# A gated mixture-of-experts block on one core: the opening chunk in another order, and the loads of x moved in SP's queue

## The chip, the core and the metric

The kernel runs on one core of a Trainium2 chip. The metric is the device time of one execution in microseconds (us). The core has a matrix engine (TensorE, PE in the rows; its weight loads are PEld), a vector engine (VectorE, DVE), a scalar engine (ScalarE, ACT), a general engine (GpSimd, POOL), and SP, which here does nothing but issue DMAs. Each engine works through its own list of instructions in order and waits at semaphores.

## The reference

x has 32 sequences of 128 positions with 128 features. Each position has one of 32 context matrices. The feed-forward part has a shared expert and 15 routed ones, of which each token takes its three likeliest.

```python
x = x + tanh(g_xattn[0]) * einsum('bsd,sod->bso', layernorm(x), ctx_1024[itok])
xt = layernorm(x)                                   # 4096 tokens, 128 features
shared = relu(xt @ sW1 + sb1) @ sW2 + sb2
probs = softmax(xt @ router_W + router_b)
top_p, top_i = top_k(probs, 3)                      # cw: top_p at top_i, 0 elsewhere
h = relu(einsum('nd,edh->neh', xt, eW1) + eb1)
routed = einsum('ned,ne->nd', einsum('neh,ehd->ned', h, eW2) + eb2, cw)
x = x + tanh(g_ffn[0]) * (shared + routed)
```

## The kernel before

**Chunks and steps.** The work is cut into 8 chunks (c = 0 to 7) of 16 positions, which is 512 tokens. In each chunk there are 16 steps (u = 0 to 15): u = 0 is the shared expert, u = 1 to 15 are the routed ones. fp32 products are made of parts: each operand is split into a high and a low part, and three matmuls give one product. `first(c, u)` makes z, the hidden layer of step u, with three matmuls of 512 columns (lines 584 to 586). VectorE's `scale` takes z, adds the bias, applies the relu and multiplies with the gate, all in one operation, which gives t (line 1130, semaphore t_ready); ScalarE copies its high part t_hi (867), and GpSimd (417) or, in a few steps, VectorE (1139) subtracts to get t_lo. `second(c, u)` adds the second layer into y_bank with three more matmuls (611 to 613). TensorE's list holds first(c, u) and then second(c, u - 5), so an expert's t has five steps to get ready. z has four banks, t eight slots. The steps at which VectorE makes t_lo are in `dve_lo`.

**The work for the next chunks** hangs on the steps by tables (`plan`), in which each stage has a step: layernorm 1 (`stats1`, `means1` on VectorE, `rsqrt1` on GpSimd, `norm1` on ScalarE), a transpose, the cross matmuls with the context matrices (`cross`, 503), the sum and layernorm 2, again transposed (523), the router's matmuls (544), softmax and top three on VectorE (`shift_logits`, `top_three`, `sum_exps`, `gates`, ending with gates_done, line 1103), and the transpose of the gates (`transpose_gates`, 560). From chunk 2 on, stats1 of chunk c + 3 stands at step 3 of chunk c, means1 and rsqrt1 at step 4, gates of chunk c + 1 at step 7, and the transpose of the gates at step 9. Chunk 0's first layernorms and router are written out by hand ahead of the loop, with `keep_awake`, transposes of the identity that nobody reads, where TensorE would be idle.

**The gates** must lie in every partition. ScalarE copies the transposed gates to SBUF, SP writes them to DRAM (`write_gates`) and reads them back with one row per expert broadcast to 128 partitions (`spread_gates`), in five groups of 2, 2, 4, 3 and 4 experts (0.5, 0.5, 1, 0.75 and 1 MB). A group of the next chunk overwrites that of this one, so each waits for t_ready of its last expert. For chunk 0 the gates of the first four experts are spread by TensorE instead (`spread_directly`, 626), a matmul with a selector, and copied by ScalarE. The offsets, that is the second layer's bias and the part of the first layer's bias that the relu form leaves out, are made once by TensorE from the raw weights (`offsets`, 662 and 665), split and transposed, and added with one matmul per chunk (`offsets_of`, 637).

**SP's queue** holds, in order: the loads of the context, x and the weights, `gather(c)` (16 DMAs that fetch the context matrix of each position), `load_x(c)` (4 DMAs of 64 KB), the gates' writes and spreads, and the stores. The last four chunks of x share their memory with the raw weights, so they are loaded late. The loop over chunks was written as follows:

```python
for c in range(NCHUNK):
    if 0 < c and c + 3 < NCHUNK:
        gather(c + 3, range(0, POS // 2))
    if c > 0:
        store(c - 1)
    if c + 1 < NCHUNK:
        write_gates(c + 1)
        spread_gates(c + 1, range(0, len(GROUP) - 1))
    if c + 3 < NCHUNK:
        gather(c + 3, range(POS // 2 if c > 0 else 0, POS))
    if c + 1 < NCHUNK:
        spread_gates(c + 1, range(len(GROUP) - 1, len(GROUP)))
    if c == 0:
        for later in range(X_EARLY + 1, NCHUNK):
            load_x(sp, later)
```

X_EARLY is 4: load_x(4) stands ahead of the loop, load_x(5), (6) and (7) at the end of its first pass.

## Time and profile before

| | us |
|---|---|
| three runs | 263.38, 257.39, 258.44; median 258.44 |
| profiled execution | 257.55 |
| its span, first to last instruction | 255.8 |
| TensorE busy in it | 238.1 |
| VectorE / GpSimd / ScalarE busy | 185.1 / 165.7 / 138.8 |

Busy times are those of the one profiled execution. TensorE's matmuls overlap their successors a little, so a matmul's own duration (about 0.40 us for 512 columns) is longer than the distance to the next one's start. In the rows, a name in brackets with an arrow is the idle time just before the instruction and what ended it. TensorE's clock has two levels, 2.4 GHz (1.0 in a row's PEclk) and 1.2 GHz (0.5).

### The profile page before, as it was taken

How to read it: one execution, taken by the hardware profiler on the slowest of the kernel's cores; microseconds unless marked ns; L12 is line 12 of the kernel's file. 1: busy time of each engine (PE TensorE's matmuls, PEld its weight loads, DVE VectorE, ACT ScalarE, POOL GpSimd, SP SyncE). 2: the span in 40 equal slices, each digit the busy share in tenths (PEclk: the TensorE clock that was granted, in tenths of full speed). 3: DMA queues.
4: the chain of work that ended last, by engine and by line, in shares of the span. 5: the costliest groups of instructions: out<-in, count | busy, mean ns of one | idle time of the engine just before them, and what ended most of it. 6: DMA issues, size and time to landing. Idle time of an engine off the chain costs nothing.

```text
span 255.8 us, 4813 instructions
## 1 busy us (share of the span) xinstructions
PE 238.1 (93%) x1349; PEld 189.7 (74%) x1349; DVE 185.1 (72%) x526; ACT 138.8 (54%) x264; POOL 165.7 (65%) x182
## 2 busy tenths in 40 slices
PE   7777896999989996999999999999999999999992
PEld 7755663788768885878887887788778888887881
DVE  3577489667677865896799778977797688745561
ACT  2265675555663784246844684387527653554431
POOL 2226389945985776559674967587648865797840
PEclk9998897999999999999999999999999999999997
DMA  6993279306975299318931794179306911690101
GB/s 187 287 309 93 81 275 314 104 19 220 335 261 141 78 318 374 92 47 316 375 90 47 269 377 137 33 224 368 127 9 166 424 64 32 215 410 8 41 1 41
DMA packets 30540, 46.73 MB, mean 183 GB/s; under 512 B 4377, under 2 KB 23098, under 8 KB 28466
## 3 DMA queue, kind: packets, MB, share of 16 engines
q1 hardware_dynamic: 29936, 46.17, 54.1%
q10 hardware_dynamic: 578, 0.26, 0.5%
q8 instruction: 11, 0.18, 0.3%
q14 instruction: 15, 0.12, 0.1%
HBM read 36.73 MB, written 2.34 MB: 153 GB/s over the span
## 4 chain that ended last, share of the span: by engine, by line
PE 79%; DVE 6%; POOL 4%; DMA 3%; issue 3%; ACT 2%; SPq 1%; DVEq 0%; POOLq 0%; ACTq 0%
PE z L584 11%; PE y_bank L611 11%; PE y_bank L612 11%; PE y_bank L613 11%; PE z L586 11%; PE z L585 11%; DMA gates_all<-in_ctx 3%; PE att_bank L503 3%; PE flip_bank L467 1%; PE att_bank L560 1%; DVE t_all L1130 1%; PE small_bank L665 1%; PE small_bank L646 1%; POOL t_lo L417 1%; PE small_bank L546 1%
## 5 line engine op out<-in xcount | busy, mean ns | idle before, releaser
L417 POOL TENSOR_TENSOR t_lo<-t_all,t_hi 128x512 fp32r<-128x512 f32 x99 | 129.9, 1324 | 52.3 <-ACT t_hi L867 51.7
L867 ACT ACTIVATE t_hi<-t_all 128x512 fp32r<-128x512 f32 x128 | 78.9, 627 | 76.0 <-DVE t_all L1130 74.7
L1130 DVE SCALAR_TENSOR_TENSOR t_all<-z,neg_b1T,gates_all 128x512 f32<-128x512 f32 x120 | 87.8, 744 | 31.4 <-PE z L586 23.9
L584 PE MATMUL z<-x_hi,w_hi 128*128 128x512 f32 x126 | 53.7, 426 | 0.0
L611 PE MATMUL y_bank<-t_hi,w_hi 128*128 128x512 f32 x128 | 51.2, 400 | 2.4 <-POOL t_lo L417 2.2
L613 PE MATMUL y_bank<-t_lo,w_hi 128*128 128x512 f32 x128 | 51.0, 398 | 0.0
L612 PE MATMUL y_bank<-t_hi,w_lo 128*128 128x512 f32 x128 | 50.9, 398 | 0.0
L586 PE MATMUL z<-x_hi,w_lo 128*128 128x512 f32 x126 | 50.3, 399 | 0.0
L585 PE MATMUL z<-x_lo,w_hi 128*128 128x512 f32 x126 | 50.1, 397 | 0.0
L1139 DVE TENSOR_TENSOR t_lo<-t_all,t_hi 128x512 fp32r<-128x512 f32 x29 | 24.8, 856 | 9.1 <-ACT t_hi L867 9.1
L611 PEld LDWEIGHTS y_bank<-t_hi,w_hi 128*128 128x128 f32 x128 | 24.3, 190 | 8.7 <-ACT t_hi L867 2.6
L613 PEld LDWEIGHTS y_bank<-t_lo,w_hi 128*128 128x128 f32 x128 | 24.2, 189 | 5.7
L584 PEld LDWEIGHTS z<-x_hi,w_hi 128*128 128x128 f32 x126 | 24.2, 192 | 5.7 <-issue 1.2
L612 PEld LDWEIGHTS y_bank<-t_hi,w_lo 128*128 128x128 f32 x128 | 24.3, 190 | 5.6
L586 PEld LDWEIGHTS z<-x_hi,w_lo 128*128 128x128 f32 x126 | 24.0, 191 | 5.7
L585 PEld LDWEIGHTS z<-x_lo,w_hi 128*128 128x128 f32 x126 | 24.3, 193 | 4.0
L770 ACT ACTIVATE xn<-x_sb,shift,rstd 128x128 f32<-128x128 f32 x28 | 12.2, 483 | 5.1 <-POOL shift L398 5.1
L758 ACT ACTIVATE xn<-x_sb,shift,rstd 128x128 f32<-128x128 f32 x28 | 12.1, 482 | 1.6 <-POOL shift L376 1.5
L1043 DVE TENSOR_TENSOR x_lo<-flip_bank,x_hi 128x512 fp32r<-128x512 f32 x7 | 4.8, 690 | 7.6 <-ACT x_hi L799 7.6
L503 PE MATMUL att_bank<-ctx_of_pos,xnT 128*32 128x128 f32 x224 | 7.6, 275 | 2.1 <-issue 2.1
L369 POOL TENSOR_TENSOR rstd<-var_eps,minus_half 128x4 f32<-128x4 f32 x8 | 8.8, 1100 | 0.7
L503 PEld LDWEIGHTS att_bank<-ctx_of_pos,xnT 128*32 128x32 f32 x224 | 5.7, 109 | 4.4 <-issue 3.3
(149 smaller groups left out, 266.3 us busy)
## 6 DMA issues: line engine op xcount, KB each, us to landing
gates_all<-gates_scratch SPq DMA_DIRECT2D x16, 1024.0 KB, 7.2
ctx_of_pos<-ctxT SPq DMA_DIRECT2D x112, 64.0 KB, 3.6
gates_all<-gates_scratch SPq DMA_DIRECT2D x14, 512.0 KB, 4.9
gates_all<-gates_scratch SPq DMA_DIRECT2D x8, 768.0 KB, 8.9
gates_all<-in_ctx SPq DMA_DIRECT2D x4, 512.0 KB, 6.6
x_sb<-in_x SPq DMA_DIRECT2D x30, 64.0 KB, 3.2
out_dram<-out_sb SPq DMA_DIRECT2D x28, 64.0 KB, 1.7
x_sb<-in_L_ffn_eW SPq DMA_DIRECT2D x1, 512.0 KB, 5.3
```

Source lines behind the costliest of these rows:

```text
L417: pool.tensor_tensor(t_lo[n][:, :], t[n], t_hi[n][:, :].bitcast(F32), ALU.subtract).then_inc(t_lo_made_pool, 1)
L503: mm = nc.tensor.matmul(att_bank[32 * q:32 * q + 32, i * D:(i + 1) * D], xnT[:, i, 32 * q:32 * q + 32], ctx_of_pos[c % 2][:, TILES * q + i ...
L584: nc.tensor.matmul(zu, w1_hi[:, u, :], x2_hi[p][:, :], start=True, stop=False)
L585: nc.tensor.matmul(zu, w1_hi[:, u, :], x2_lo[p][:, :], start=False, stop=False)
L586: nc.tensor.matmul(zu, w1_lo[:, u, :], x2_hi[p][:, :], start=False, stop=True).then_inc(z_done, 1)
L611: nc.tensor.matmul(y_bank[:, :], w2_hi[:, u, :], t_hi[n][:, :], start=c == 0 and u == 0, stop=False)
L612: nc.tensor.matmul(y_bank[:, :], w2_lo[:, u, :], t_hi[n][:, :], start=False, stop=False)
L613: mm = nc.tensor.matmul(y_bank[:, :], w2_hi[:, u, :], t_lo[n][:, :], start=False, stop=ends)
L770: last = nc.scalar.activation(xn2[:, i, :], x_sb[:, c * TILES + i, :], ACT.Identity, bias=shift2[:, i:i + 1], scale=rstd2[:, i:i + 1])
L867: nc.scalar.activation(t_hi[n][:, :], t[n], ACT.Copy).then_inc(t_hi_made, 1)
L1130: nc.vector.scalar_tensor_tensor(t[n], z[u % Z_BANKS][:, :], neg_b1T[:, u:u + 1], gates_all[:, u - 1, :], ALU.max, ALU.mult).then_inc(t_re ...
L1139: nc.vector.tensor_tensor(t_lo[n][:, :], t[n], t_hi[n][:, :].bitcast(F32), ALU.subtract).then_inc(t_lo_made_dve, 1)
```

## The change

**The opening.** VectorE scales 10 of the 16 context matrices of chunk 0 and ScalarE 6 (12 and 4 before). The router's weights are split on VectorE while it waits for GpSimd; layernorm 1 of chunk 1 goes behind layernorm 2 of chunk 0, and on GpSimd behind the first two pieces of w1_lo. first(0, 4) stands ahead of the transposes of the gates. The four direct spreads stand in a row, each in a bank of its own (small_bank, y_bank, att_bank, flip_bank), the second one copied by VectorE, the others by ScalarE; the gates go to att_bank and cross(1) to small_bank for it. `keep_awake` has other counts.

**Chunk 0.** The offsets are made in steps 6 to 9 (4, 4, 4 and 3 experts) in att_bank, split at step 10, transposed and copied at step 11, and added for chunk 0 at its step 14; before, that was steps 11 to 13, 15, and steps 0, 2 and 4 of chunk 1. VectorE also makes t_lo of step 3. The high parts of w2's first two pieces are made by ScalarE before the softmax.

**SP.** write_gates(0) goes ahead of load_x(2), gather(2) ahead of load_x(3). In the pass of chunk 1 gather(4) is issued whole at its head and store(0) behind the first four spreads. load_x(5), (6) and (7) stand at the end of the passes of chunks 1, 2 and 3.

The core of the diff:

```diff
@@ dve_lo
-        return [0, 5] if c == 0 else [11, 13, 15] if c == LAST else [1, 5, 9, 13]
+        return [0, 3, 5] if c == 0 else [11, 13, 15] if c == LAST else [1, 5, 9, 13]
@@ banks
-        direct_bank = [flip_bank, small_bank]
+        direct_bank = [small_bank, y_bank, att_bank, flip_bank]
-            return small_bank if c == 0 else flip_bank if c == 1 else att_bank
+            return flip_bank if c == 1 else att_bank
+        def cross_bank(c):
+            return small_bank if c == 1 else att_bank
@@ SP
             gather(1)
+            write_gates(0)
             load_x(sp, 2)
-            write_gates(0)
...
             spread_gates(0, range(DIRECT, len(GROUP)))
+            gather(2)
             load_x(sp, 3)
-            gather(2)
...
                 if 0 < c and c + 3 < NCHUNK:
-                    gather(c + 3, range(0, POS // 2))
-                if c > 0:
+                    gather(c + 3, range(0, POS if c == 1 else GATHER_FIRST))
+                if c > 1:
                     store(c - 1)
                 if c + 1 < NCHUNK:
                     write_gates(c + 1)
                     spread_gates(c + 1, range(0, len(GROUP) - 1))
-                if c + 3 < NCHUNK:
-                    gather(c + 3, range(POS // 2 if c > 0 else 0, POS))
+                if c == 1:
+                    store(0)
+                if c != 1 and c + 3 < NCHUNK:
+                    gather(c + 3, range(GATHER_FIRST if c > 0 else 0, POS))
                 if c + 1 < NCHUNK:
                     spread_gates(c + 1, range(len(GROUP) - 1, len(GROUP)))
-                if c == 0:
-                    for later in range(X_EARLY + 1, NCHUNK):
-                        load_x(sp, later)
+                if 0 < c and X_EARLY + c < NCHUNK:
+                    load_x(sp, X_EARLY + c)
@@ GpSimd
             pool.wait_ge(first_normed, 2)
+            for n in range(0, 2):
+                lo_w1(n)
             rsqrt1(1)
-            for n in range(0, 4):
+            for n in range(2, 4):
                 lo_w1(n)
@@ TensorE
             first(0, 2)
             first(0, 3)
+            first(0, 4)
+            keep_awake(4, y_bank)
+            transpose_gates(0)
             transpose_xn(1)
-            transpose_gates(0)
-            first(0, 4)
-            spread_directly(0)
-            spread_directly(1)
+            keep_awake(3, y_bank)
+            for e in range(4):
+                spread_directly(e)
             cross(1)
...
-                    if c == 0 and 11 <= u <= 13:
-                        offsets(range(5 * (u - 11), 5 * (u - 10)))
-                    if c == 0 and u == 5:
-                        second(0, 0)
-                        spread_directly(2)
-                    if c == 0 and u == 6:
-                        spread_directly(3)
...
+                    if c == 0 and 6 <= u <= 9:
+                        offsets(range(4 * (u - 6), min(4 * (u - 5), E)))
@@ ScalarE
             hi_w1(8, 16)
-            norm1(1, 0)
-            norm1(1, 1)
+            hi_w2(0, 4)
+            hi_w2(4, 8)
             exps(0)
             shared_t(0)
             hi_t(0, 0)
+            norm1(1, 0)
+            norm1(1, 1)
+            copy_gates(0)
+            act.wait_ge(ctx_transposed, CTX_BANKS)
+            copy_spread(0)
             copy_xnT(1)
-            hi_w2(0, 4)
-            copy_gates(0)
-            copy_spread(1)
-            hi_w2(4, 8)
+            copy_spread(2)
+            copy_spread(3)
@@ VectorE
-                    if c == 0 and u == 15:
+                    if c == 0 and u == 10:
                         split_offsets()
-                    if c == 1 and u == 2:
+                    if c == 0 and u == 11:
                         copy_offsets()
```

TensorE's list around the direct spreads of chunk 0, before (626 is a spread, 503 the cross matmuls of chunk 1, 584 to 586 are a first, 611 to 613 a second):

```order
35 L584 MATMUL z<-x_hi,w_hi 128x512
36 L585 MATMUL z<-x_lo,w_hi 128x512
37 L586 MATMUL z<-x_hi,w_lo 128x512
38 L626 MATMUL flip_bank<-gatesT_parts,selector 128x512
39 L626 MATMUL small_bank<-gatesT_parts,selector 128x512
40 L503 MATMUL att_bank<-ctx_of_pos,xnT 32x128 x16
```

The same place after:

```order
37 L690 MATMUL y_bank<-ident 128x128 x4
38 L571 MATMUL att_bank<-ident,gates_tok 112x128 x4
39 L476 MATMUL flip_bank<-ident,xn 128x128 x4
40 L690 MATMUL y_bank<-ident 128x128 x3
41 L639 MATMUL small_bank<-gatesT_parts,selector 128x512
42 L639 MATMUL y_bank<-gatesT_parts,selector 128x512
43 L639 MATMUL att_bank<-gatesT_parts,selector 128x512
44 L639 MATMUL flip_bank<-gatesT_parts,selector 128x512
45 L514 MATMUL small_bank<-ctx_of_pos,xnT 32x128 x16
```

The first(0, 4) that stood ahead of the spreads now stands ahead of the transposes (571 gates, 476 xn), and the third and fourth spread have come up from steps 5 and 6.

VectorE's list at steps 3 to 5 of chunk 0, before (1130 is scale, 1029 and 1036 are layernorm 2 of chunk 1, 1145 is w1_lo):

```order
65 L1130 SCALAR_TENSOR_TENSOR t_all<-z,neg_b1T,gates_all 128x512
66 L1029 BN_STATS bn<-x_sb 128x6 x2
67 L1036 BN_AGGR mean_var<-bn 128x2 x4
68 L1130 SCALAR_TENSOR_TENSOR t_all<-z,neg_b1T,gates_all 128x512
69 L1145 TENSOR_TENSOR w_lo<-x_sb,w_hi 128x512
70 L1130 SCALAR_TENSOR_TENSOR t_all<-z,neg_b1T,gates_all 128x512
```

And after:

```order
64 L1142 SCALAR_TENSOR_TENSOR t_all<-z,neg_b1T,gates_all 128x512
65 L1041 BN_STATS bn<-x_sb 128x6 x2
66 L1048 BN_AGGR mean_var<-bn 128x2 x4
67 L1142 SCALAR_TENSOR_TENSOR t_all<-z,neg_b1T,gates_all 128x512
68 L1151 TENSOR_TENSOR t_lo<-t_all,t_hi 128x512
69 L1157 TENSOR_TENSOR w_lo<-x_sb,w_hi 128x512
```

One t_lo more stands on VectorE, between the scale of step 4 and w1_lo.

SP's queue from the last spread of chunk 1's gates on, before (281 are spreads, 257 and 264 the gather's register load and DMAs):

```order
126 L281 DMA gates_all<-gates_scratch 128x2048
127 L247 DMA x_sb<-in_x 32x512 x12
128 L257 TENSOR_LOAD idx
129 L264 ISA
130 L264 DMA ctx_of_pos<-ctxT 128x128
```

And SP's queue at the end of chunk 1's pass, after:

```order
159 L276 DMA gates_scratch<-gatesT 15x512
160 L286 DMA gates_all<-gates_scratch 128x1024 x2
161 L286 DMA gates_all<-gates_scratch 128x2048
162 L286 DMA gates_all<-gates_scratch 128x1536
163 L294 DMA out_dram<-out_sb 32x512 x4
164 L286 DMA gates_all<-gates_scratch 128x2048
165 L252 DMA x_sb<-in_x 32x512 x4
166 L262 TENSOR_LOAD idx
167 L269 ISA
168 L269 DMA ctx_of_pos<-ctxT 128x128
```

The twelve loads of x are gone from behind the spreads of chunk 1's gates; four stand behind those of chunk 2's, and four each behind those of chunks 3 and 4.

## Rows read from the trace of the kernel before

**Rows 1.** The page's busy time, share of the span and instructions of each engine.

```profile
PE 238.1 (93%) x1349; PEld 189.7 (74%) x1349; DVE 185.1 (72%) x526; ACT 138.8 (54%) x264; POOL 165.7 (65%) x182
```

**Rows 2.** TensorE's waits: us in total, times, longest.

```profile
PE y_bank L611 <- POOL t_lo L417: 2.2, 1, 2.2
PE att_bank L503 <- issue: 2.1, 1, 2.1
...
PE y_bank L637 <- ACT y_sb L839: 1.4, 1, 1.4
...
PE flip_bank L523 <- ACT xn L770: 0.6, 1, 0.6
```

**Rows 3.** Timeline of the opening, VectorE and TensorE: start, us, instruction.

```profile
14.11 2.44 DVE L1194 TENSOR_SCALAR ctx_of_pos<-ctxT,scales 128x128 f32 x12 [0.26 <-DVE ctxT L989]
...
24.13 0.67 PE L597 MATMUL z<-x_lo,w_hi 128*128 128x512 f32 x1 [0.54 <-POOL w_lo L403]
```

**Rows 4.** Timeline of TensorE in chunk 0, to the start of chunk 1.

```profile
32.52 0.50 PE L584 MATMUL z<-x_hi,w_hi 128*128 128x512 f32 x1
...
41.47 0.63 PE L613 MATMUL y_bank<-t_lo,w_hi 128*128 128x512 f32 x1
41.90 0.63 PE L584 MATMUL z<-x_hi,w_hi 128*128 128x512 f32 x1
...
61.50 0.40 PE L584 MATMUL z<-x_hi,w_hi 128*128 128x512 f32 x1
```

**Rows 5.** Windows: length, busy time of PE, PEld, DVE, ACT, POOL, PEclk, DMA.

```profile
32.50:45.20 12.70, 9.75 (x35) 6.59 (x33) 11.48 (x29) 8.33 (x16) 11.45 (x14) 0.87 0.87 296
...
125.92:136.42 10.50, 10.50 (x76) 8.04 (x74) 9.58 (x39) 4.39 (x8) 8.10 (x9) 1.00 0.37 126
```

**Rows 6.** Timeline of VectorE and ScalarE, ends of chunks 0 and 1.

```profile
61.67 0.25 DVE L1158 CAST off_blocks<-small_bank 128x16 fp32r<-128x16 f32 x2
...
84.57 0.59 ACT L822 ACTIVATE gatesT<-att_bank 16x512 f32<-16x512 f32 x1 [0.35 <-PE att_bank L560]
```

**Rows 7.** Timeline of SP's queue: start, time taken to issue, DMA.

```profile
72.51 5.53 SPq L247 DMA_DIRECT2D x_sb<-in_x  x12
...
87.41 0.46 SPq L271 DMA_DIRECT2D gates_scratch<-gatesT  x1
...
122.36 0.64 SPq L281 DMA_DIRECT2D gates_all<-gates_scratch  x1
```

**Rows 8.** Landings, by issue: spreads 33.0-33.5, loads 34.9-35.5, 48.6-50.1, spreads 89.9-90.4, gather 96.3, spread 122.4.

```profile
DMA to landing us min/median/max: 6.4/7.6/8.9
...
DMA to landing us min/median/max: 8.0/8.0/8.0
...
DMA to landing us min/median/max: 2.0/2.0/2.1
...
DMA to landing us min/median/max: 7.1/8.0/8.8
...
DMA to landing us min/median/max: 4.5/4.5/4.5
...
DMA to landing us min/median/max: 8.4/8.4/8.4
```

**Rows 9.** Timeline of VectorE and TensorE around gates_done, chunks 2 and 3.

```profile
109.55 0.22 DVE L1103 TENSOR_TENSOR gates_tok<-gates_tok 128x60 fp32r<-128x60 f32 x1
...
125.92 0.86 DVE L967 BATCH_NORM_STATS2 bn<-x_sb 128x6 f32<-128x128 f32 x4
...
136.48 0.65 PE L560 MATMUL att_bank<-ident,gates_tok 128*112 128x128 f32 x4
```

**Rows 10.** Landings of the spread issued at 96.9 and of the gather at 98.7.

```profile
DMA to landing us min/median/max: 7.9/7.9/7.9
...
DMA to landing us min/median/max: 4.2/4.2/4.2
```

More of the change, by code:

```diff
@@ L1191, in _ @@
             for i in range(TILES):
-                for q in range(3):
-                    n = TILES * q + i
+                for n in range(i, PICK_ACT, TILES):
                     last = nc.vector.tensor_scalar(ctx_of_pos[0][:, n, :],
@@ L1214, in _ @@
               .then_inc(biases_copied, 1)
+            norm_first(1)
             lo_first(0)
             lo_first(1)
+            stats1(1)
+            means1(1)
             shift_logits(0)
```

140 lines of the change are left out of this document (72 added, 68 removed).

## The prediction

> **What bounds the kernel now.** I read the busy table first, then TensorE's waits, then the timeline of each stretch in which a wait stands, then the DMA queue of SP and its landings. The reader is to see in the busy table that TensorE works for 93% of the span and no other engine for over 72% [rows 1]: time comes or goes only where TensorE waits or runs at its lower clock. Its waits inside the steady part are few [rows 2]: 2.2 us for a t_lo of GpSimd in chunk 0, 2.1 us before the cross matmuls of chunk 4, 1.4 us for the copy of y, 0.6 us for the xn2 of chunk 1. The profiled execution took 257.55 us with a span of 255.8, so 1.75 us lie around the span; it is 0.9 us below the median of 258.44. I add to 257.55.
>
> I write first(c,u) and second(c,u) for the two triples of matmuls of step u of chunk c.
>
> **Part 1, up to first(0,5).** VectorE picks 10 matrices instead of 12, at 2.44/12 = 0.20 us each [rows 3]: 0.4 us off a chain that TensorE waits on. ScalarE's two more picks run beside them. GpSimd now makes w1_lo ahead of rsqrt1(1); in the trace the w1_lo ended TensorE's wait at 24.13 us [rows 3], and by the order of the work it can be there some 1.5 us sooner. But I don't carry this through to first(0,5): first(0,4) goes ahead of the gates' transposes, and all four spreads stand in a row, the last of which waits for xnT, which ScalarE copies behind the gates and the first spread, and cross(1) waits for the same copy. ScalarE and VectorE get there with what they did in between before. So I take 0.4 us from the picks and zero for the rest, with bounds of 1.5 us won and 1.0 us lost.
>
> **Part 2, chunk 0 from first(0,5)** (32.52 us in the trace) **to first(1,0)** (61.50 us) [rows 4]. t_lo of step 3 moves from GpSimd, where it stood behind rsqrt2(1), to VectorE. The offsets' matmuls go from steps 11 to 13 to steps 6 to 9: the sum is the same, but they fill time in which TensorE had waited. I take off the waits of 2.2 and 0.6 us [rows 2]; the stretch at 1.2 GHz that followed the long one, seven matmuls at 0.43 us from start to start (41.47 to 41.90) [rows 4] where the full clock's step of six in 1.4 us has 0.23, 1.4 us; and the two spreads that stood among the steps, 0.5 us. I add 1.0 us for the wait that is next: the xn2 of chunk 1 is made on ScalarE behind t_hi of steps 7 and 8, and those wait for VectorE's chain. With the 0.4 us of part 1: **-4.1 us** at the start of chunk 1. Bounds: -6.6, with no new wait and part 1's 1.5, and -0.5, if VectorE, busy for 11.48 of 12.70 us in this stretch [rows 5], is what TensorE really follows, so that the offsets only stand before a work that waits. The transpose of the offsets and their matmul with the gates go from chunk 1 to chunk 0 at no change of the sum.
>
> **Part 3, chunk 1.** The copy of y, which TensorE waited for, stands on ScalarE behind a norm1 that waits for GpSimd, and GpSimd's work began late with a rsqrt2 that waited for VectorE, where split_offsets stood in between (from 61.67 us, 0.4 us) [rows 6]. It is gone from there: **-0.5 us** of the 1.4 (0 to -1.4).
>
> **Part 4, chunks 2 to 4.** cross(4) waited until the last gather of its second half had landed, issued at 96.3 us and 4.5 us to landing [rows 8]. The gather is now issued whole, in the place where twelve loads of x stood (72.51 us) [rows 7], so this wait goes.
>
> The loads don't vanish. load_x(5), (6) and (7) now stand behind the last spread of the gates of chunks 2, 3 and 4, which itself waits for t_ready of step 15 of the chunk before. VectorE wants the data in stats1(c+3) at step 3 of chunk c, in order, with all of its other work behind it. In the trace stats1(6) begins at 125.92 us [rows 9], whereas the spread ahead of its load is issued only at 122.36 us [rows 7]. Do the loads wait for that spread's 1 MB? The landings say so: in chunk 0 the spread issued at 33.5 us took 8.9 us, to 42.4, and the load issued at 35.5, behind it, 8.0 us, to 43.5, while loads with nothing large ahead took 2.0 [rows 8]. So I let the loads land 1.0 us after the spread ahead of them.
>
> *Chunk 3.* The spread lands at 122.36 + 8.4 = 130.8 [rows 8], the loads at 131.8; VectorE stands for 5.8 us. From stats1 to gates_done it was busy for 9.58 of 10.50 us [rows 5], so it catches up 0.9 us. And gates_done is what TensorE waits for next: its transposes begin at 136.48 us, right at the end of that stretch [rows 9]. TensorE loses 5.8 - 0.9 = **+4.9 us**. *Chunk 4* has the same order and the same loads: **+4.9 us**. *Chunk 2.* write_gates(2) went out at 87.41 us behind store(0), though ScalarE had the gates at 84.57 + 0.59 = 85.2 us [rows 6, 7]; it now stands ahead of the store and goes 2.2 us sooner. The fourth spread, issued at 90.4 with 8.8 us [rows 8], then lands at 97.0, the last one behind it 3.0 us later (1 MB in chunk 0: 39.4 to 42.4), the loads at 101.0, and gates_done follows 9.6 us of VectorE's work later, at 110.6 instead of 109.8 [rows 9]: **+0.8 us**, in which the end of cross(4)'s wait is contained.
>
> Bounds of each of the three: 2.8 us less, if loads overtake the spread as a gather does (rival B); 1 us more. The gathers that now come behind the loads have a whole chunk of time and cost nothing.
>
> *Clock.* Of the two waits of over 2 us inside the run one was followed by a stretch at 1.2 GHz that cost 1.4 us, the other, in chunk 2, by none [rows 2, 4]. The two waits of 5 us are longer; I take one such stretch for both, **+1.4 us** (0 to 2.8).
>
> Sum: -4.1 - 0.5 + 0.8 + 4.9 + 4.9 + 1.4 = +7.4; 257.55 + 7.4 = **265.0 us**. With the bounds added as far as they are likely together this case reaches from 260.5 to 269.
>
> **A rule weighed.** In one place a later transfer came in ahead of an earlier one: a gather issued at 98.7 us took 4.2 us, to 102.9, and the spread issued before it, at 96.9, took 7.9, to 104.8 [rows 10]. The Trainium skill (DMA: Bandwidth & Descriptors, "Queues, rings and completion order") says that each DMA engine takes the descriptors of a ring in order, but that completion is not FIFO per issuing engine. By it the loads might land ahead of the spread; the trace agrees for this gather, and for the loads of chunk 0 it doesn't. That is rival B.
>
> **Rivals.** *A, faster: the loads are in time.* Then the gains stand alone: 257.55 - 4.1 - 0.5 - 2.1 = 250.9 us. For it: loads with nothing ahead land in 2.0 us, and four issued from 123.0 us on would be there at 126.9, 1 us late, which VectorE catches up. It decides whether the spread's bytes are still in the queue. Against it: the 8.0 us of chunk 0. Chance 0.20.
>
> *B, no change: the loads overtake the spread.* As the gather, 1.8 us ahead of it, so 2.8 us sooner than I take. VectorE stands for 3.0 us in chunks 3 and 4, TensorE loses 2.1 in each, and chunk 2 wins 2.0: 257.55 - 4.6 - 2.0 + 4.2 = 255.2 us. Chance 0.20.
>
> *C, slower: the forecast,* 265.0 us. Chance 0.50.
>
> *D, slower still: the loads late, and no more than 1.5 us of gain in chunk 0,* because VectorE and GpSimd set its pace whatever TensorE finds to do: 265.0 + 2.6 = 267.6 us. Chance 0.10.
>
> **How the numbers follow.** 2% of 258.44 are 5.2 us, about what a measurement of this kernel tells from no change: faster is below 253.3 us, slower above 263.6. Faster is A, 0.20. Same is B and the lower edge of C, 0.18 + 0.12 = 0.30. Slower is the rest, 0.50. A range for 8 in 10 takes in B and most of A: 250 to 269.5 us; the forecast's own is 260.5 to 269.
>
> **What would show it.** In the changed kernel's trace: VectorE idle for 4 to 6 us before the bn_stats that follow step 3 of chunks 2, 3 and 4, released by the DMA of x; TensorE idle for 3 to 5 us before the gates' transposes at step 9 of these chunks, part of it perhaps already at second(c,4), since means1 and rsqrt1 come late too and GpSimd's t_lo stands behind them; no wait at cross(4); none of 2 us at second(0,3); first(1,0) at 57.4 us. If those bn_stats don't wait, A or B is right. If first(1,0) comes at 60 us or later, part 2 is wrong. A forecast for the whole can also fail by the clock: two slow stretches more than I count are 2.8 us.

## The result, and the profile after

The changed kernel takes **268.48 us** (median of 4 runs, 267.73 to 269.63), the kernel before 259.57 us beside it (257.39 to 263.38). The ratio is 1.0376, with a 95% interval of 1.028 to 1.0472: slower. Medians here are of all executions of a kernel, ratios leave out those over 1.5% above its fastest, the slow ones, in which TensorE has the lower clock for longer. The prediction was 265.0 us, case C, with a range of its own of 260.5 to 269. The profiled execution took 269.63 us with a span of 267.8, which is 12.0 us more than the 255.8 of before.

The busy line of the changed kernel, against [rows 1]:

```profile
PE 239.6 (89%) x1355; PEld 190.5 (71%) x1355; DVE 187.5 (70%) x527; ACT 138.6 (52%) x264; POOL 164.1 (61%) x181
```

TensorE is busy for 1.5 us more, VectorE for 2.4. The other 10.5 us are TensorE standing still. Its waits (us in total, times, longest), against [rows 2]:

```profile
PE att_bank L571 <- DVE gates_tok L1115: 7.0, 3, 2.6
PE small_bank L656 <- DVE logits L1072: 5.8, 3, 3.5
PE flip_bank L476 <- ACT xn L767: 1.7, 1, 1.7
...
PE y_bank L649 <- ACT y_sb L841: 1.3, 1, 1.3
PE flip_bank L571 <- DVE gates_tok L1115: 1.1, 1, 1.1
PE flip_bank L534 <- ACT xn L779: 0.8, 1, 0.8
```

The first two lines are new, and each has three occurrences, one in each of chunks 2, 3 and 4. 571 are the transposes of the gates. 656 is the transpose of y of the chunk before into small_bank, which waits until VectorE has read the logits out of that bank (`logits_summed`). The two waits of the kernel before, for GpSimd's t_lo and at cross(4), are gone. What VectorE itself waits for:

```profile
DVE bn L970 <- DMA x_sb<-in_x: 20.5, 4, 8.0
```

The timeline of VectorE has three of the four in the steady part, at stats1(5), (6) and (7) (the fourth is in the opening):

```profile
101.54 0.87 DVE L970 BATCH_NORM_STATS2 bn<-x_sb 128x6 f32<-128x128 f32 x4 [8.03 <-DMA x_sb<-in_x]
...
132.42 0.87 DVE L970 BATCH_NORM_STATS2 bn<-x_sb 128x6 f32<-128x128 f32 x4 [4.75 <-DMA x_sb<-in_x]
...
163.61 0.87 DVE L970 BATCH_NORM_STATS2 bn<-x_sb 128x6 f32<-128x128 f32 x4 [5.04 <-DMA x_sb<-in_x]
```

In the kernel before the second of these began at 125.92 us without a wait [rows 9]. SP's queue in the changed kernel (start, time to issue):

```profile
73.47 10.46 SPq L269 DMA_DIRECT2D ctx_of_pos<-ctxT  x16
83.98 0.62 SPq L276 DMA_DIRECT2D gates_scratch<-gatesT  x1
85.78 1.76 SPq L286 DMA_DIRECT2D gates_all<-gates_scratch  x4
87.58 2.36 SPq L294 DMA_DIRECT2D out_dram<-out_sb  x4
89.98 0.42 SPq L286 DMA_DIRECT2D gates_all<-gates_scratch  x1
90.45 1.91 SPq L252 DMA_DIRECT2D x_sb<-in_x  x4
```

And the landings of the five spreads of that pass (85.8 to 90.0 us), of its four loads (90.4 to 91.9), and of the last spread of the next pass (123.9) with three of the loads behind it (124.6 to 125.7):

```profile
DMA to landing us min/median/max: 4.0/7.1/9.7
...
DMA to landing us min/median/max: 8.4/8.7/9.6
...
DMA to landing us min/median/max: 7.6/7.6/7.6
...
DMA to landing us min/median/max: 5.3/5.5/5.9
```

The last spread of the first pass lands 9.7 us after its issue at 89.98, at 99.7. The first load behind it took 8.8 us, to 99.2, and the fourth 9.6 us, to 101.5, where VectorE is released. In the next pass the spread lands at 131.5, the first three loads at 130.5 to 131.0 (5.9, 5.5 and 5.3 us after their issues at 124.6, 125.2 and 125.7), and the fourth, issued at 126.1, 6.3 us later at 132.4. So the loads, 0.25 MB that take 2.0 us with nothing large ahead [rows 8], come in together with the megabyte that was issued before them, and the last of them, for which VectorE waits, 1.8 and 1.0 us behind it (0.8 in the pass after that).

To see where the 12.0 us arose I take the distances from one set of the gates' transposes to the next, in us, for all kernels of this study (E1 to E12 are described below):

| | 1st | to 2nd (chunk 0) | to 3rd (chunk 1) | to 4th (chunk 2) | to 5th (chunk 3) | to 6th (chunk 4) | to 7th | to 8th |
|---|---|---|---|---|---|---|---|---|
| before | 28.54 | 26.01 | 29.38 | 25.89 | 26.66 | 26.62 | 26.58 | 25.10 |
| after | 27.07 | 25.86 | 28.04 | 30.52 | 30.88 | 31.19 | 28.15 | 25.12 |
| E1 | 26.03 | 25.85 | 28.25 | 23.76 | 26.60 | 26.60 | 26.59 | 25.10 |
| E2 | 28.63 | 28.56 | 29.35 | 31.29 | 30.81 | 31.50 | 26.60 | 25.05 |
| E3 | 25.93 | 25.85 | 28.04 | 26.35 | 29.93 | 29.95 | 26.60 | 25.07 |
| E4 | 28.12 | 28.71 | 29.38 | 23.77 | 26.63 | 26.65 | 26.61 | 25.12 |
| E5 | 26.37 | 25.87 | 28.07 | 23.77 | 27.41 | 27.40 | 27.40 | 25.11 |
| E6 | 26.30 | 25.86 | 28.05 | 24.71 | 27.40 | 27.40 | 27.40 | 25.11 |
| E7 | 26.42 | 25.87 | 28.04 | 24.33 | 30.48 | 32.08 | 28.14 | 25.11 |
| E8 | 26.25 | 25.88 | 28.03 | 26.05 | 26.61 | 26.60 | 26.59 | 25.09 |
| E9 | 26.00 | 25.87 | 28.20 | 31.54 | 30.78 | 31.66 | 28.14 | 25.04 |
| E10 | 26.61 | 27.04 | 28.25 | 24.16 | 26.62 | 26.60 | 26.91 | 25.07 |
| E11 | 26.48 | 27.91 | 28.24 | 23.76 | 26.59 | 26.59 | 26.63 | 25.10 |
| E12 | 26.27 | 25.85 | 28.24 | 30.67 | 26.61 | 26.62 | 26.58 | 25.10 |

The third set stands at 83.93 us before and 80.97 after. After minus before is then -2.96 up to there, +4.63, +4.22, +4.57 in chunks 2, 3 and 4, +1.57 behind them: +12.03 in sum. The 1.57 is a stretch at the low clock. The windows of the changed kernel around it (length, busy time of PE, PEld, DVE, ACT, POOL, then PEclk):

```profile
171.00:174.00 3.00, 0.45 (x5) 0.45 (x5) 2.90 (x9) 0.63 (x1) 1.80 (x2) 1.00 0.00 0
174.00:178.00 4.00, 4.00 (x13) 3.20 (x12) 3.62 (x11) 2.71 (x5) 1.89 (x3) 0.60 0.28 73
```

TensorE was busy for 0.45 of 3.00 us, and then worked without a gap for 4.00 us at a mean clock of 0.60.

### The profile page after: what moved, and what is told of

It reads as the page before. It is cut to its first block, busy times and chain, and to the rows that moved or that the text cites. A ratio compares the mean times of both kernels' runs of the same rounds, so it can differ in the third digit from the quotient of the medians.

```text
span 267.8 us, 4829 instructions
## 1 busy us (share of the span) xinstructions
PE 239.6 (89%) x1355; PEld 190.5 (71%) x1355; DVE 187.5 (70%) x527; ACT 138.6 (52%) x264; POOL 164.1 (61%) x181
## 4 chain that ended last, share of the span: by engine, by line
PE 45%; DVE 17%; SPq 15%; DMA 13%; issue 5%; ACT 2%; POOL 1%; DVEq 0%; ACTq 0%; POOLq 0%
SPq L269 9%; DMA x_sb<-in_x 8%; PE z L595 6%; PE y_bank L625 6%; PE y_bank L624 6%; PE y_bank L626 6%; PE z L597 6%; PE z L596 6%; DVE t_all L1142 4%; DMA gates_all<-in_ctx 4%; SPq L252 2%; DVE t_lo L1151 2%; SPq L286 2%; DVE gates_tok L1115 2%; DVE bn L970 1%
## 5 line engine op out<-in xcount | busy, mean ns | idle before, releaser
L424 POOL TENSOR_TENSOR t_lo<-t_all,t_hi 128x512 fp32r<-128x512 f32 x98 | 128.3, 1321 | 51.4 <-ACT t_hi L867 50.4
L867 ACT ACTIVATE t_hi<-t_all 128x512 fp32r<-128x512 f32 x128 | 79.0, 627 | 90.1 <-DVE t_all L1142 88.8
L1151 DVE TENSOR_TENSOR t_lo<-t_all,t_hi 128x512 fp32r<-128x512 f32 x30 | 27.1, 903 | 7.7 <-ACT t_hi L867 7.7
L970 DVE BATCH_NORM_STATS2 bn<-x_sb 128x6 f32<-128x128 f32 x32 | 6.9, 279 | 20.5 <-DMA x_sb<-in_x 20.5
L373 POOL TENSOR_SCALAR var_eps<-mean_var 128x4 f32<-128x4 f32 x8 | 2.2, 269 | 27.2 <-DVE mean_var L977 27.0
L571 PE MATMUL att_bank<-ident,gates_tok 128*112 128x128 f32 x28 | 4.4, 281 | 7.0 <-DVE gates_tok L1115 7.0
L656 PE MATMUL small_bank<-ident,y_sb 128*128 128x128 f32 x28 | 4.7, 297 | 5.8 <-DVE logits L1072 5.8
```

The lines of the kernel that those rows point to most:

```text
L424: pool.tensor_tensor(t_lo[n][:, :], t[n], t_hi[n][:, :].bitcast(F32), ALU.subtract).then_inc(t_lo_made_pool, 1)
L867: nc.scalar.activation(t_hi[n][:, :], t[n], ACT.Copy).then_inc(t_hi_made, 1)
L1151: nc.vector.tensor_tensor(t_lo[n][:, :], t[n], t_hi[n][:, :].bitcast(F32), ALU.subtract).then_inc(t_lo_made_dve, 1)
```

## The experiments

Two theories stood against each other: the late loads are the loss (theory 1), or the new opening with its banks is (theory 2). Each kernel ran beside the kernel before on the same chip. The kernel before had medians of 256.07 to 260.33 us in these groups of runs, so differences of one or two us are read from the traces and not from the medians.

### E1: the loads one pass earlier

```diff
-                if 0 < c and X_EARLY + c < NCHUNK:
-                    load_x(sp, X_EARLY + c)
+                if X_EARLY + 1 + c < NCHUNK:
+                    load_x(sp, X_EARLY + 1 + c)
```

> The changed kernel with one edit: load_x(5), (6) and (7) stand at the end of the passes of chunks 0, 1 and 2, one pass sooner. Theory 1, the late loads are the loss: VectorE's waits of 8.0, 4.7 and 5.0 us before stats1 of chunks 2, 3 and 4 go, TensorE's 7.0 us before the gates' transposes and 5.8 us before the transpose of y go with them, and what is left is the gain of the opening (3.0 us by the gates' transposes of chunk 1, 83.93 us before and 80.97 after) and of cross(4) (2.1 us): 252 to 255 us. Theory 2, the loads only show where time is lost anyway, by the opening's order and banks: VectorE waits for something else at the same place and the time stays at 264 us or more.

Measured: 252.2 us (251.54 to 252.97), ratio to before 0.9816 (0.9713 to 0.9919). VectorE waits for x only in the opening, and the first lines of TensorE's waits hold neither the gates of a steady chunk nor the logits:

```profile
PE flip_bank L476 <- ACT xn L767: 1.7, 1, 1.7
...
PE flip_bank L571 <- DVE gates_tok L1115: 1.1, 1, 1.1
```

Three loads issued one pass sooner are worth 268.48 - 252.2 = 16.3 us by the medians. E1 has the new opening and banks as they were, so theory 1 holds and theory 2 doesn't.

### E2: the late loads alone, in the kernel before

```diff
-                if c == 0:
-                    for later in range(X_EARLY + 1, NCHUNK):
-                        load_x(sp, later)
+                if 0 < c and X_EARLY + c < NCHUNK:
+                    load_x(sp, X_EARLY + c)
```

> The kernel before with one edit: load_x(5), (6) and (7) moved from the end of the pass of chunk 0 to the ends of the passes of chunks 1, 2 and 3. Theory 1: the loads land about 1 us after the spread ahead of them, which landed at 104.8, 130.8 and about 157 us in the trace of before; with 9.6 us of VectorE's work from stats1 to gates_done the transposes of the gates come 6 us late in chunk 2, and some 4.5 us each in chunks 3 and 4, and the clock costs up to 3 us: 270 to 276 us. Theory 2, the new opening is the loss: 257 to 260 us, as before.

Measured: 274.57 us (273.75 to 275.95), ratio 1.0682 (1.0536 to 1.0828), with before at 260.33. The two waits of chunks 2 and 3 in VectorE's timeline:

```profile
107.90 0.87 DVE L966 BATCH_NORM_STATS2 bn<-x_sb 128x6 f32<-128x128 f32 x4 [8.65 <-DMA x_sb<-in_x]
138.69 0.87 DVE L966 BATCH_NORM_STATS2 bn<-x_sb 128x6 f32<-128x128 f32 x4 [4.68 <-DMA x_sb<-in_x]
```

The distances in chunks 2, 3 and 4 grow by 5.4, 4.2 and 4.9 us, 14.4 in sum, against 15.6 between E1 and the changed kernel. So the late loads cost with the old opening about what they cost with the new one. The rest of E2's distance to before isn't the loads: its chunk 0, where nothing was changed, took 28.56 us and not 26.01, with more of the low clock (see E4).

### E7: only load_x(5) put back in time

```diff
-                if 0 < c and X_EARLY + c < NCHUNK:
-                    load_x(sp, X_EARLY + c)
+                for later in [[X_EARLY + 1], [], [X_EARLY + 2], [X_EARLY + 3], [], [], [], []][c]:
+                    load_x(sp, later)
```

> The changed kernel with load_x(5) alone put back to the end of the pass of chunk 0; (6) and (7) stay late. It separates chunk 2 from chunks 3 and 4. By the distances between the gates' transposes of before and after, chunk 2 lost 4.6 us and chunks 3 and 4 lost 4.2 and 4.6, and the slow clock behind them 1.6. Theory 1: VectorE's wait of 8.0 us goes and those of 4.7 and 5.0 us stay, which gives 268.5 - 4.6 - 2.1 (the wait of cross(4) that no longer hides in it is already gone, so the whole of chunk 2's loss and this gain come out) = 262 to 264 us. If one late load were enough to set the whole course behind it, as a delay that is carried on, the time would stay at 267 us or more.

Measured: 263.33 us (262.54 to 265.01), ratio 1.0251 (1.0099 to 1.0403). VectorE's waits for x left in the steady part:

```profile
125.19 0.87 DVE L970 BATCH_NORM_STATS2 bn<-x_sb 128x6 f32<-128x128 f32 x4 [4.33 <-DMA x_sb<-in_x]
157.27 0.87 DVE L970 BATCH_NORM_STATS2 bn<-x_sb 128x6 f32<-128x128 f32 x4 [5.46 <-DMA x_sb<-in_x]
```

Each late load is paid for in its own chunk: the distance in chunk 2 goes from 30.52 to 24.33 us, and those of chunks 3 and 4 stay at 30.5 and 32.1. The expectation took off 6.7 us for chunk 2 and named 262 to 264 us. The distance fell by 6.2, chunk 4 was 0.9 longer, and the medians differ by 5.2.

### E3: another queue, and 2 us sooner

```diff
@@ ScalarE, step loop
+                    if u == NE - 1 and 0 < c and X_EARLY + c < NCHUNK:
+                        load_x(act, X_EARLY + c)
@@ SP
-                if 0 < c and X_EARLY + c < NCHUNK:
-                    load_x(sp, X_EARLY + c)
```

> The changed kernel with the late loads issued by ScalarE, at its step 15 of chunks 1, 2 and 3, which is the same moment as SP's last spread of the gates but not behind it in SP's queue. If the loads are late because they stand behind the spread's megabyte in the order of one queue, they land 2 to 3 us after issue, VectorE waits under 1 us, and the time is 254 to 258 us. If the bytes of the spread fill the DMA engines for whatever queue, the loads still take 5 us or more to land, and the time is 262 us or more. In between, both count.

Measured: 260.27 us (259.28 to 260.88), ratio 1.0111 (0.9989 to 1.0233). ScalarE's queue at chunk 2 (its issue takes 1.90 us, then VectorE's wait), and the landings of the four loads and of the five spreads beside them:

```profile
87.33 1.90 ACTq L252 DMA_DIRECT2D x_sb<-in_x  x4
...
96.23 0.87 DVE L970 BATCH_NORM_STATS2 bn<-x_sb 128x6 f32<-128x128 f32 x4 [2.36 <-DMA x_sb<-in_x]
```

```profile
DMA to landing us min/median/max: 5.8/6.6/7.4
...
DMA to landing us min/median/max: 4.2/8.1/10.4
```

In chunks 3 and 4 the loads took 4.7 to 5.9 us, and the waits are 0.40 and 0.29 us. The expectation's first case was a landing in 2 to 3 us, its second 5 us or more; what came lies between in time, at 260.3 us. The loads take 5 to 7 us and not 2 although no spread stands ahead of them in their queue; the DMA engines were busy throughout with what SP had issued (a mean share of 1.02 and 1.06 in the windows from 118 to 122 and from 122 to 126 us). The Trainium skill (DMA: Bandwidth & Descriptors, "Queues, rings and completion order") says that each DMA engine goes round between the queues that have work, a packet from each; these landings agree with it.

What the other queue is worth in itself is less than the waits suggest, because E3 is not the same moment. ScalarE issued the loads 1.5 to 2.0 us ahead of the last spread, SP behind it. Counted from the gates' transposes of the chunk, the last load went out 1.9 us sooner than in the changed kernel in all three chunks. It was in flight for 7.4, 5.9 and 5.4 us against 9.6, 6.3 and 6.4, so 2.2, 0.4 and 1.0 us less. The rest of the shorter waits, 1.5 to 2.1 us, is no gain: VectorE itself comes to stats1 later by that much.

It comes later in the main because issuing is work for ScalarE: 1.90 us for the four loads of chunk 2, 2.48 and 2.21 in chunks 3 and 4, and TensorE then waits for its x_hi, 1.4 us in chunk 3 and 1.1 in chunk 4. In chunk 2 TensorE waits 1.9 us for the gates:

```profile
106.17 0.65 PE L569 MATMUL att_bank<-ident,gates_tok 128*112 128x128 f32 x4 [1.88 <-DVE gates_tok L1115]
122.59 0.25 PE L551 MATMUL small_bank<-router_parts,x_hi 128*128 128x32 f32 x1 [1.41 <-ACT x_hi L806]
```

These waits are 1.4 of the 3.3 us that chunks 3 and 4 (29.9 us each) take more than E1's 26.6. The other part is the low clock right behind them, a mean of 0.66 over 122 to 126 us and of 0.58 over 154 to 158 us.

### E5 and E6: stats1 at step 11, with the loads late (E5) and a pass earlier (E6)

```diff
-    LATE = dict(stats1=3, means1=4, rsqrt1=4)
+    LATE = dict(stats1=11, means1=12, rsqrt1=12)
```

> The changed kernel with its late loads, but with stats1 of VectorE at step 11 instead of 3 and means1, rsqrt1 at step 12 instead of 4. The loads landed some 8 us after stats1 stood at VectorE's head, and eight steps are over 13 us. If the loss is only that VectorE's other work stands behind stats1 in its list, VectorE's waits for the DMA of x go and the time is 251 to 255 us. If the late spreads and gathers that came with it cost in themselves, or if layernorm 1 gets too late for its transpose, the time is 258 us or more, with TensorE waiting for xn.

> The changed kernel with both cures: the loads of x a pass sooner and stats1 at step 11. If the pass-earlier variant has no loss left in its loads, this brings nothing more: 251.5 to 253 us. If stats1 at step 3 still stood in the way of softmax and top three in chunks 1 to 4, under 251 us. If step 11 is a worse place for VectorE, behind t_lo of step 9 and among the outputs, over 253 us.

Measured: E5 254.3 us (253.66 to 254.61), ratio 0.9868 (0.9751 to 0.9986); E6 254.82 us (254.09 to 255.4), ratio 0.9888 (0.9807 to 0.9969). E5 has the changed kernel's SP queue untouched, and VectorE's one wait for x is that of the opening:

```profile
DVE bn L970 <- DMA x_sb<-in_x: 2.6, 1, 2.6
```

The last load of chunk 2's pass landed at 101.4 us (issued at 91.2, 10.2 in flight), no sooner than in the changed kernel, and stats1 wanted it at 109.5. So the late landing costs nothing by itself. It costs because VectorE's whole list stands behind the one instruction that wants it: the same loads at the same time are free when that instruction stands eight steps later. The new place has a price of its own, 0.8 us in each of chunks 3, 4 and 5 (27.4 against 26.6 us), 0.5 us of which TensorE waits for GpSimd's t_lo behind a rsqrt1 at step 12:

```profile
PE y_bank L624 <- POOL t_lo L424: 1.6, 3, 0.5
```

E6's expectation missed in the bound that I took as likely; its third case (a worse place, over 253 us) came true.

### E4 and E8: the wait at cross(4)

E4 is the kernel before with the new loop over SP's queue and the loads of E1. E8 is E1 with gather(4) in halves and store(0) first, as before:

```diff
-                    gather(c + 3, range(0, POS if c == 1 else GATHER_FIRST))
-                if c > 1:
+                    gather(c + 3, range(0, POS // 2 if c == 1 else GATHER_FIRST))
+                if c > 0:
                     store(c - 1)
...
-                if c == 1:
-                    store(0)
-                if c != 1 and c + 3 < NCHUNK:
-                    gather(c + 3, range(GATHER_FIRST if c > 0 else 0, POS))
+                if c + 3 < NCHUNK:
+                    gather(c + 3, range(POS // 2 if c == 1 else GATHER_FIRST if c > 0 else 0, POS))
```

> The kernel before with the changed kernel's loop over SP's queue (gather(4) whole at the head of the pass of chunk 1, store(0) later), and load_x(5), (6) and (7) at the ends of the passes of chunks 0, 1 and 2; opening and chunk 0 untouched. Its distance to before is the price of the wait at cross(4) (2.1 us in the trace of before); its distance to the pass-earlier variant of the changed kernel (252.2 us) is the opening with the offsets. If the two terms are what the traces say, about 2 and 3 us: 255 to 257.5 us. If the opening brings nothing: 252 to 253 us. If taking the wait away brings nothing, as what is next takes its place: 258 us or more.

> The pass-earlier variant of the changed kernel with gather(4) split in two halves around the spreads again and store(0) first, as in the kernel before. If the whole gather is what took away TensorE's wait at cross(4), the wait of about 2 us comes back: 254 to 255 us. If the other order of the loads has freed the queue enough, the wait stays away and the time is 252 us.

Measured: E4 255.65 us (253.29 to 262.61, 12 runs), ratio 0.9894 (0.9835 to 0.9952); E8 254.43 us (253.75 to 256.06), ratio 0.9887 (0.9799 to 0.9975). E8 has the wait again, which E1 hasn't:

```profile
PE att_bank L512 <- issue: 2.2, 1, 2.2
```

The distance in chunk 2 is 25.89 us before and 26.05 in E8, and 23.77 in E4 and 23.76 in E1: the term is 2.1 to 2.3 us, as the trace of before said, with the old opening and with the new.

E4 against E1 also gives the opening: 255.65 - 252.2 = 3.5 us by the medians, 0.9894 - 0.9816 of 260, or 2.0 us, by the ratios. The traces have the third transposes at 83.93 us before, 80.97 after and 80.13 in E1, so 3.0 to 3.8.

But the profiled execution of before was a lucky one. E2 and E4 have its opening and its chunk 0 unchanged, and their third transposes come at 86.5 and 86.2 us. They have the wait of 2.2 us and the low stretch behind it too, and in them the low clock goes on or comes back, to 48 us and once more between 52 and 56. E2:

```profile
44.00:48.00 4.00, 3.10 (x10) 2.33 (x10) 1.92 (x4) 2.73 (x7) 3.77 (x6) 0.50 0.35 95
...
52.00:56.00 4.00, 4.00 (x18) 3.27 (x17) 3.83 (x14) 1.97 (x4) 1.32 (x1) 0.57 0.09 19
```

Before has 0.90 and 1.00 there, and E1 has 1.00 from 20 to 64 us. So the new opening is worth about 3 us against an execution like the profiled one of before and some 6 us against one like these. The runs fit: the kernel before varies between 255.7 and 264.5 us in these groups, E1 between 251.5 and 253.0.

### E9: the second half of the gather behind the loads

```diff
-                    gather(c + 3, range(0, POS if c == 1 else GATHER_FIRST))
+                    gather(c + 3, range(0, POS // 2 if c == 1 else GATHER_FIRST))
...
                     load_x(sp, X_EARLY + c)
+                if c == 1:
+                    gather(c + 3, range(POS // 2, POS))
```

> The changed kernel, loads late as in it, but gather(4) in halves: eight positions at the head of the pass of chunk 1, eight behind load_x(5) at its end. It tests why the loads of chunk 2 came 3.4 us later than the prediction had them. In the changed kernel gather(4) took SP 10.5 us to issue, to 83.9 us, and write_gates(2) went out right behind it at 83.98 us, though the gates were there some 1.7 us sooner. If that issue time is what held the gates and all behind them, write_gates(2) goes out at about 82.3 us and VectorE's first wait for x falls from 8.0 to about 6 us; the second half of the gather then lands late and TensorE waits at cross(4) in exchange, so the time is 267 to 271 us. If the four spreads wait for t_ready of chunk 1 or for bytes in any case, VectorE's wait stays at 8 us.

Measured: 269.35 us (267.4 to 270.19), ratio 1.0372 (1.0301 to 1.0443). SP's queue, VectorE's wait and TensorE's at cross(4):

```profile
71.83 5.61 SPq L269 DMA_DIRECT2D ctx_of_pos<-ctxT  x8
81.32 0.37 SPq L276 DMA_DIRECT2D gates_scratch<-gatesT  x1
...
98.84 0.87 DVE L972 BATCH_NORM_STATS2 bn<-x_sb 128x6 f32<-128x128 f32 x4 [6.23 <-DMA x_sb<-in_x]
...
100.40 1.94 PE L516 MATMUL att_bank<-ctx_of_pos,xnT 128*32 128x128 f32 x32 [5.45 <-issue]
```

With 5.6 us of gather in the way, SP stands ready when the gates come. The gates' transposes were at 80.07 us here and at 80.97 in the changed kernel, so write_gates(2) went out 1.25 us behind them instead of 3.0, and VectorE's wait is 6.2 us instead of 8.0. The issue time of the gather did hold up the gates, by 1.8 us. What it saves there it pays back at cross(4), 5.45 us.

### E12: the loads where they stood in the kernel before

```diff
-                if 0 < c and X_EARLY + c < NCHUNK:
-                    load_x(sp, X_EARLY + c)
+                if c == 0:
+                    for later in range(X_EARLY + 1, NCHUNK):
+                        load_x(sp, later)
```

> The changed kernel with load_x(5), (6) and (7) all at the end of the pass of chunk 0, where they stood in the kernel before: the change without its late loads. If only being in time counts, 251.5 to 253 us, as with one load a pass (252.2 us). If the 5.5 us in which SP issues twelve loads push gather(4) and write_gates(2) behind, TensorE or VectorE waits in chunk 2 and the time is 254 us or more.

Measured: 257.15 us (254.11 to 258.71, 6 runs), ratio 0.9892 (0.9824 to 0.996). It is 5 us slower than E1 by the medians. The profiled execution is the slowest of the six and loses 6.9 us, all in chunk 2 (30.67 against 23.76 us):

```profile
71.85 5.53 SPq L252 DMA_DIRECT2D x_sb<-in_x  x12
78.54 10.17 SPq L269 DMA_DIRECT2D ctx_of_pos<-ctxT  x16
88.75 0.62 SPq L276 DMA_DIRECT2D gates_scratch<-gatesT  x1
```

```profile
94.80 0.75 DVE L1143 SCALAR_TENSOR_TENSOR t_all<-z,neg_b1T,gates_all 128x512 f32<-128x512 f32 x1 [6.97 <-DMA gates_all<-gates_scratch]
...
96.25 0.37 PE L554 MATMUL small_bank<-router_parts,x_hi 128*128 128x32 f32 x1 [3.69 <-issue]
```

Twelve loads and a whole gather together keep SP issuing until 88.7 us. The gates go out at 88.75 instead of 84.34 us in E1, and VectorE waits 7.0 us for their spread, where E1 has 2.8 at the same place. TensorE stands for 3.7 us; the rest of the 6.9 is the low clock behind that wait (a mean of 0.50 from 98 to 102 us), which isn't the same in every run, as the fastest of the six took 254.1 us. The gather whole and the twelve loads in a row don't go together; the loads had to be spread over the passes, but one pass earlier than the change has them.

### E10 and E11: what took the wait of 2.2 us away

E10 is E1 with `dve_lo` of chunk 0 as before; E11 is E10 with the high parts of w2 late:

```diff
-        return [0, 3, 5] if c == 0 else ...
+        return [0, 5] if c == 0 else ...
@@ E11, ScalarE
             hi_w1(8, 16)
-            hi_w2(0, 4)
-            hi_w2(4, 8)
             exps(0)
...
             copy_xnT(1)
+            hi_w2(0, 4)
             copy_spread(2)
+            hi_w2(4, 8)
```

> The pass-earlier variant of the changed kernel (252.2 us) with one part of the opening undone: t_lo of step 3 of chunk 0 is made by GpSimd again, not by VectorE. If this move is what took away TensorE's wait of 2.2 us at second(0,3), a wait of 1.5 to 2.5 us comes back there, a stretch at the low clock may follow, and the time is 254 to 257 us, with a wider spread between runs. If GpSimd's earlier start alone would do, the wait stays away, and VectorE, with 0.7 us less work, shortens the waits of 1.7 us for xn and 1.1 us for gates_done: 251 to 252 us.

> The variant with t_lo of step 3 back on GpSimd (252.9 us) with one more part of the opening undone: ScalarE makes the high parts of w2's first two pieces behind the copy of xnT and the third spread, near where they stood in the kernel before, and not ahead of the softmax. In the kernel before GpSimd stood idle for 3.8 us until one of these was there and began its w2_lo at 32.7 us; in the variant it began at 28.4 us. If this is what took TensorE's wait of 2.2 us away, GpSimd's w2_lo begins at 31 us or later, TensorE waits 1.5 us or more for t_lo of GpSimd in chunk 0, and the time is 254.5 to 258 us, as the wait also brings a stretch at the low clock. If the wait was taken away by GpSimd's part of the opening that is still in place (two pieces of w1_lo ahead of rsqrt1(1)) or by TensorE's other order, no such wait appears and the time stays at 252 to 253.5 us.

Measured: E10 252.87 us (251.15 to 254.1), ratio 0.9739 (0.9673 to 0.9805); E11 254.01 us (253.2 to 254.63), ratio 0.988 (0.9785 to 0.9975), with before at 256.07 beside E11. GpSimd's start on w2_lo in E10 and in E11:

```profile
28.40 1.86 POOL L416 TENSOR_TENSOR w_lo<-w_raw,w_hi 128x256 fp32r<-128x256 f32 x2
```

```profile
31.15 1.41 POOL L416 TENSOR_TENSOR w_lo<-w_raw,w_hi 128x256 fp32r<-128x256 f32 x2 [2.86 <-ACT w_hi L885]
```

In E11 GpSimd begins 2.8 us later than in E10 (32.73 us before, where the whole opening runs 2 us later) and has the extra t_lo, and still TensorE never waits for a t_lo in chunk 0. Instead it waits 1.1 us at first(0,5) and 1.6 us for xn2 (0.8 in E1):

```profile
PE flip_bank L534 <- ACT xn L779: 1.6, 1, 1.6
...
PE z L595 <- DVE t_all L1142: 1.1, 1, 1.1
```

Neither expectation was met: E10 has no wait at second(0,3), as in its second case, but at 252.9 us lies above the 251 to 252 named for it, and E11's 254.0 lies between its two cases. The chunk 0 column of the table has 25.85 us in E1, 27.04 in E10, 27.91 in E11. E11's 2.1 us over E1 are these waits. E10's waits for xn2 and xn are 1.4 and 0.95 us against 0.8 and 1.7 in E1, no more in sum; its 1.2 us are a low stretch of the clock (a mean of 0.57 from 44 to 48 us). So with t_lo of step 3 on GpSimd the early high parts of w2 are worth some 2 us in waits. For the t_lo on VectorE the traces show no gain but the low stretch, which E1's profiled execution hasn't and E10's has, and the runs can't tell E10 from E1: their ratios of 0.9739 and 0.9816 have intervals that overlap.

Neither was what took the wait of 2.2 us away. What is left of the opening in E11 is TensorE's other order, above all the offsets' matmuls in steps 6 to 9, and GpSimd's two early pieces of w1_lo. No run takes these away, but E11's trace allows an estimate. GpSimd's t_lo of step 3 and TensorE's second(0,3), which wants it:

```profile
37.54 1.28 POOL L424 TENSOR_TENSOR t_lo<-t_all,t_hi 128x512 fp32r<-128x512 f32 x1
...
39.55 0.39 PE L624 MATMUL y_bank<-t_hi,w_hi 128*128 128x512 f32 x1
```

The t_lo is there at 38.8 us, 0.7 before TensorE comes. Two sets of offsets' matmuls, 2.1 us together, lie between first(0,5) and second(0,3). Without them TensorE would come at 37.4 and wait 1.4 us. The t_lo is also earlier, 6.6 us behind first(0,5)'s start and not 8.2 as before; had it stayed there, TensorE would wait 0.9 us even with the offsets. By this estimate, worked out from the rows of E11 and before, the wait is gone only because both came together, and the offsets are the larger part.

## Why the prediction was right or wrong

**The sign was right, and so was the mechanism of the late loads.** The last of the four loads landed 0.8 to 1.8 us behind the spread ahead of them, VectorE stood at stats1 until then, and TensorE behind VectorE; E1, E2, E5 and E7 show it from four sides. The prediction had all four at 1.0 us behind the spread. The first two or three in fact came in ahead of it, by 0.2 to 0.4 us in chunk 2, 0.5 to 1.0 in chunk 3 and 1.0 to 1.7 in chunk 4, so an overtaking as in rival B exists, but it is small, and it does not help where the last load is the one waited for. What the Trainium skill (DMA: Bandwidth & Descriptors, "Queues, rings and completion order") says of completion, that it isn't first in, first out per issuing engine, agrees with these landings; the 2.8 us that rival B made of it were not there. Rival A is what E1 shows, 252.2 us against the 250.9 worked out for it, but not with the loads where the change puts them. The total came out 3.5 us low; the steps missed by more, in both directions.

**Chunks 3 and 4**, +4.9 us each: measured +4.22 and +4.57. The stall was put at 5.8 us and is 4.75 and 5.04, since the spread took 7.6 us and not 8.4. VectorE then caught up 0.5 us of it, not 0.9. Where TensorE pays was only partly seen: the text had it before the gates' transposes, perhaps at second(c,4). Of the wait 1.0 and 1.3 us come earlier, at the transpose of y, which needs small_bank, which VectorE's logits hold.

**Chunk 2**, +0.8 us: measured **+4.63**. This is the step that failed most, in the wait that it gave write_gates(2). It let write_gates(2) go 2.2 us sooner, as store(0) no longer stood ahead of it. It didn't ask what else stood there now: gather(4), whole, takes SP 10.46 us to issue and ended at 83.93 us, while the gates were there at 82.2, when ScalarE's copy was done:

```profile
81.61 0.59 ACT L828 ACTIVATE gatesT<-att_bank 16x512 f32<-16x512 f32 x1 [0.35 <-PE att_bank L571]
```

To compare on one scale I add to the changed kernel's times the 2.96 us that it was ahead. The fourth spread was predicted at 88.2 us and went at 90.1 (+1.9); the last spread lands at 102.6 against 100.0 (0.7 more, with 9.7 us in flight); the last load is 1.8 behind it and not 1.0 (0.8 more). That is 3.4 of the 3.8 us; for the rest, VectorE's way from stats1 to the gates' transposes took 9.95 us and not 9.6. E9 halves the gather and gets 1.8 us of VectorE's wait back, which confirms the first and largest of the three. That the wait of cross(4) goes was right, to two tenths (E4, E8).

**Parts 1 and 2**, -4.1 us at first(1,0): measured -2.45 (61.50 to 59.05), and -3.5 in E1 with the same opening; the 1.0 us between these two lies ahead of the first transposes (27.07 and 26.03 us), where both kernels are the same. Up to first(0,5) the change won 0.9 us where 0.4 were put. The slow stretch in which the opening stood in the kernel before, from 24.13 us on with a step of 0.43 us a matmul [rows 3, 4], is gone from the changed kernel. The failing term is the "1.0 us for the wait that is next". The next waits are 0.8 us for xn2, 1.7 us for xn at step 11 and 1.1 us for gates_done, 3.6 in sum. The offsets' matmuls had stood in steps 11 to 13. They filled steps 6 to 9 for TensorE, and in their old place they had stood right ahead of the transposes of xn and of the gates, which now wait. The prediction counted them as a filler in the new place and as nothing in the old. That these waits are what the offsets had covered is read from the traces; no run moved the offsets alone. The cause that the prediction gave for the end of the 2.2 us, the filler, is by the estimate from E11 the larger part of it, and a t_lo that comes sooner the smaller. (The bound of -6.6 us counts the 0.4 us of part 1 twice; by its own terms it is -6.2.)

**Part 3**, -0.5 us by a shorter wait for the copy of y: that wait is 1.27 us against 1.44 [rows 2]. From first(1,0) to the third transposes the kernel does win 0.5 us (2.45 to 2.96), but of that wait only 0.2; the work on the offsets that left chunk 1 is the likely rest.

**Clock**, +1.4 us: right in size, in part by luck. One low stretch was forecast, and there are two in the changed kernel, at 103 to 107 and at 174 to 178 us. The first has a mean clock of 0.57:

```profile
103.00:107.00 4.00, 3.42 (x11) 2.95 (x12) 3.86 (x24) 1.52 (x3) 2.17 (x5) 0.57 0.00 0
```

It cost hardly anything, as VectorE, busy for 3.86 of these 4.00 us, set the pace up to gates_done, for which TensorE still waited 1.7 us. The second costs 1.57 us. Had the first stood where TensorE sets the pace, the term would have been about twice as large.

The terms now add up: the third transposes 1.6 us less gain, chunk 2 3.8 more, chunks 3 and 4 0.7 and 0.3 less, the clock 0.2 more: 7.4 + 4.6 = 12.0 us.

## What to carry to other kernels

When a transfer is moved back in a queue, look for the instruction that wants it and count what is listed behind that instruction on its engine: E5 left the transfer late and moved the instruction, and the whole loss was gone but for 2 us. Count SP's issue time as work: a gather of 16 DMAs occupied it for 10.5 us here, and the latency-critical write behind it waited for that, not for data. And a filler that is moved can open the hole that it had filled: price both places. Last, one trace is one execution: chunk 0 of the kernel before took 26.0 us in its own profile and 28.6 and 28.7 in those of E2 and E4, which ran the same code there. The lowest median of the study is E1's, the changed kernel with its three late loads one pass earlier: 252.2 us, ratio to before 0.9816 (0.9713 to 0.9919). E10 at 252.9 us isn't told from it.

## What the runs showed of the hardware

- Four loads of 64 KB landed in 2.0 us with nothing large ahead, in 4.1 to 4.6 us in E1 behind the last spread of chunk 0's pass, in 5.0 to 6.4 us behind the last spread alone in chunks 3 and 4, and in 8.4 to 9.6 us behind five spreads of one queue. Issued 2 us sooner from another queue beside the same spreads, they took 4.7 to 5.9 us in chunks 3 and 4 and 5.8 to 7.4 in chunk 2. The four loads behind the next spreads in E1, where nobody waits for them, took 9.2 to 10.1 us:

```profile
DMA to landing us min/median/max: 4.1/4.3/4.6
...
DMA to landing us min/median/max: 9.2/9.4/10.1
```

- Issuing isn't free on ScalarE: four loads kept its queue for 1.9 to 2.5 us, about what SP needs (1.9 to 2.0), but there the engine has other work.
- Waits of the same length didn't bring the same clock. In the changed kernel the wait of 2.62 us at 173.56 us was followed by a low stretch (the window from 174 us above), the wait of 2.63 us at 142.37 us by none:

```profile
142.00:146.00 4.00, 3.63 (x18) 3.04 (x19) 3.97 (x13) 1.90 (x4) 1.48 (x2) 1.00 0.26 68
```

What told the two apart stays open.
